# Bisection passes and last twisted factorisation: polynomial recurrences in segments of 16 rows in place of pivot recurrences over 63 rows

## The diff under test

The pivots are replaced by polynomials. The matrix is cut into 8 segments of 16 rows, 4 taken from the top down and 4 from the bottom up, and all of them run at once: for each shift and segment two solutions of p(i) = (d(i) - shift) p(i-1) - e^2 p(i-2) are carried (one with the segment's own start, one with the start that the segment before feeds in). One row is two products and a sum over 160 elements (2 solutions x 8 segments x 10 shifts), for 15 rows. Short chains of ratios then join the segments. Sign changes are counted on GpSimd for the middle rows, on VectorE for the last ones; the signs that ScalarE took before are gone. The last factorisation does the same at one shift over all 8 segments in both directions (32 elements a row), joins them in 6 steps, and works the ratios out with operations over 256 elements. The matrix is scaled by 4, and some memsets are added ahead on GpSimd.

```diff
--- before.py
+++ after.py
...
+SCALE = 4.0
+SEG = 16
+SEGS = N // SEG
+PER_DIR = SEGS // 2
+CH = 2 * PER_DIR
+CW_ROW = CH * SHIFTS
+STATE = 2 * CW_ROW
+EARLY = 4
+LAST = SEG - 1
+CHUNK = 4
+FCH = 2 * SEGS
...
+        def state(i):
+            if i < 0:
+                return before_first[:, :]
+            return seg[:, coef0 + i * STATE:coef0 + (i + 1) * STATE]
+        def direct(first, last):
+            return view(seg, coef0 + first * STATE, (STATE, last - first), (1, CW_ROW))
+        def coef(i):
+            return view(seg, coef0 - i * CW_ROW, (0, 2), (1, CW_ROW))
+        def two(t):
+            return t.rearrange("p (u c) -> p u c", u=2)
+        def three(t):
+            return t.rearrange("p (u c s) -> p u c s", u=2, s=SHIFTS)
+        def row_link(i):
+            return view(row_links, i * CH, (0, 2), (1, CH), (0, SHIFTS))
+        def coef_rows(way, first, last):
+            n = last - first
+            dst = view(seg, coef0 - first * CW_ROW + way * (CW_ROW // 2), (-CW_ROW, n), (SHIFTS, PER_DIR), (1, SHIFTS))
+            at, step = (first, 1) if way == 0 else (HALF + SEG - 1 - first, -1)
+            d = view(d_row, at, (step, n), (SEG, PER_DIR), (0, SHIFTS))
+            return dst, d, view(shifts, 0, (0, n), (0, PER_DIR), (1, SHIFTS))
...
+        def fin_coef(i):
+            return view(d_less_lam, i, (0, 2), (SEG - 1 - 2 * i, 2), (SEG, SEGS))
+        def fin_row_link(i):
+            return view(links, i, (0, 2), (SEG - 2 * i, 2), (SEG, SEGS))
+        def four(t):
+            return t.rearrange("p (u w h) -> p u w h", u=2, h=SEGS)
...
+            def late_coefs(ps):
+                gp.wait_ge(shifts_ready, ps + 1)
+                for way in range(2):
+                    dst, d, shift = coef_rows(way, EARLY, SEG)
+                    pool.tensor_tensor(dst, d, shift, ALU.subtract).then_inc(coefs_ready, 1)
+            def count_turns(ps):
+                flags = turn_flags[:, 0:CHUNK * CW_ROW]
+                gp.wait_ge(rows_ready, ps * LAST + 1)
+                then_pool(pool.tensor_scalar(turn_flags[:, CHUNK * CW_ROW:], state(0)[:, 0:CW_ROW], 0.0, None, ALU.is_lt))
+                for chunk in range(3):
+                    first = 1 + chunk * CHUNK
+                    gp.wait_ge(rows_ready, ps * LAST + first + CHUNK - 1)
+                    then_pool(pool.tensor_tensor(turns[:, :].rearrange("p (i c) -> p i c", i=CHUNK), direct(first, first + CHUNK),
+                                                 direct(first - 1, first + CHUNK - 1), ALU.mult))
+                    if chunk == 0:
+                        then_pool(pool.tensor_scalar(flags, turns[:, :], 0.0, None, ALU.is_lt))
+                        continue
+                    then_pool(pool.tensor_scalar(chunk_flags[:, :], turns[:, :], 0.0, None, ALU.is_lt))
+                    last = pool.tensor_tensor(flags, flags, chunk_flags[:, :], ALU.add)
+                    if chunk == 1:
+                        then_pool(last)
+                last.then_inc(turns_counted, 1)
+            late_coefs(0)
...
-            for ps in range(LOCAL_PASSES):
-                gp.wait_ge(early_signs, 2 * SHIFTS * (ps + 1))
-                then_pool(pool.tensor_tensor(sign_sums[:, 0:SHIFTS], sign_sums[:, 0:SHIFTS], sign_sums[:, SHIFTS:2 * SHIFTS], ALU.add))
-                then_pool(pool.tensor_scalar(sign_sums[:, 0:SHIFTS], sign_sums[:, 0:SHIFTS], 0.5, LATE - HALF + 0.0, ALU.mult, ALU.add))
-                pool.tensor_scalar(count_limits[:, :], sign_sums[:, 0:SHIFTS], row_index, None, ALU.add).then_inc(early_counted, 1)
-            gp.wait_ge(chosen_ready, 1)
-            then_pool(pool.tensor_scalar(pivots, pivots, HUGE, -HUGE, ALU.min, ALU.max))
-            then_pool(pool.tensor_tensor(pivots_v, pivots_v, chosen.unsqueeze(1).to_broadcast([N, N, SHIFTS]), ALU.mult))
-            inner = ((q_fwd, slice(0, HALF - 1)), (q_bwd, slice(HALF + 1, N)))
-            for i in range(1, SHIFTS):
-                for q_, rows_ in inner:
-                    first = pivots_v[:, rows_, 0] if i == 1 else q_[:, rows_]
-                    then_pool(pool.tensor_tensor(q_[:, rows_], first, pivots_v[:, rows_, i], ALU.add))
-            pool.tensor_copy(sign_tmp[:, 59:60], q_fwd[:, 0:1]).then_inc(pivots_chosen, 1)
+            count_turns(0)
+            late_coefs(1)
+            count_turns(1)
...
-            def early_signs_of(ps):
-                for half, (rows_, pivot) in enumerate(((slice(0, HALF - LATE), fwd_pivot), (slice(HALF + LATE, N), bwd_pivot))):
-                    act.wait_ge(pivot, ps * HALF + HALF - LATE)
-                    if half == 0 and ps > 0:
-                        act.wait_ge(early_counted, ps)
-                    for i in range(SHIFTS):
-                        at = half * SHIFTS + i
-                        A_.activation(sign_scratch[:, at * (HALF - LATE):(at + 1) * (HALF - LATE)], pivots_v[:, rows_, i], ACT.Sign,
-                                      accum_out=sign_sums[:, at:at + 1]).then_inc(early_signs, 1)
...
+            pe.wait_ge(fin_rows, LAST)
             keep_warm(*[CW] * 8)
-            pe.wait_ge(fwd_pivot, pivots0 + HALF + 1)
+            pe.wait_ge(fin_joined, 3 * (SEGS - 2))
...
+            D.tensor_scalar(A, lap, SCALE, None, ALU.mult).then_inc(a_ready, 1)
+            then(stt(y_scaled, lap[:, 0:1], SCALE, below[:, 0:1], ALU.mult, ALU.mult))
...
-            def count_negative(ps, go, factors=False, last=False):
...
-                for k in range(1, HALF):
-                    q = N - 1 - k
...
-                    if factors and k == FACTORS_AT:
+            def early_coefs():
+                for way in range(2):
+                    dst, d, shift = coef_rows(way, 0, EARLY)
+                    early = ops(D.tensor_tensor(dst, d, shift, ALU.subtract))
+                return early
+            def link_term(ps, i):
+                dve.wait_ge(rows_ready, ps * LAST + max(i - 2, 0))
+                return ops(D.tensor_tensor(three(seg_link[:, i % 2 * STATE:(i % 2 + 1) * STATE]), row_link(i), three(state(i - 2)), ALU.mult))
+            def segment_rows(ps, early):
+                done_rows = ps * LAST
+                linked = link_term(ps, 1)
+                after(early)
+                for i in range(1, SEG):
+                    if i == EARLY:
+                        dve.wait_ge(coefs_ready, 2 * ps + 2)
+                    dve.wait_ge(rows_ready, done_rows + i - 1)
+                    term, link = ops(D.tensor_tensor(two(seg_term[:, :]), coef(i), two(state(i - 1)), ALU.mult)), linked
+                    if i < LAST:
+                        linked = link_term(ps, i + 1)
+                    if ps == 0 and i == FACTORS_AT:
                         ln_factors(1, 0, NB)
-                    dve.wait_ge(fwd_pivot, ps * HALF + k)
-                    D.reciprocal(recips[:, 0:SHIFTS], pivots_v[:, k - 1, :]).then_inc(fwd_recip, 1)
-                    dve.wait_ge(bwd_pivot, ps * HALF + k)
-                    D.reciprocal(recips[:, SHIFTS:2 * SHIFTS], pivots_v[:, q + 1, :]).then_inc(bwd_recip, 1)
-                    dve.wait_ge(fwd_recip, ps * (HALF - 1) + k)
-                    stt(pivots_v[:, k, :], recips[:, 0:SHIFTS], neg_e2[:, k - 1:k], pivots_v[:, k, :],
-                        ALU.mult, ALU.add).then_inc(fwd_pivot, 1)
-                    dve.wait_ge(bwd_recip, ps * (HALF - 1) + k)
-                    stt(pivots_v[:, q, :], recips[:, SHIFTS:2 * SHIFTS], neg_e2[:, q:q + 1], pivots_v[:, q, :],
-                        ALU.mult, ALU.add).then_inc(bwd_pivot, 1)
-                dve.wait_ge(fwd_pivot, ps * HALF + HALF)
-                dve.wait_ge(bwd_pivot, ps * HALF + HALF)
-                if last:
-                    go(D.tensor_copy(edge_pivots[:, SHIFTS:2 * SHIFTS], pivots_v[:, HALF, :]))
-                    go(D.tensor_copy(edge_pivots[:, 0:SHIFTS], pivots_v[:, HALF - 1, :]))
-                go(D.reciprocal(recips[:, 0:SHIFTS], pivots_v[:, HALF - 1, :]))
-                go(stt(pivots_v[:, HALF, :], recips[:, 0:SHIFTS], neg_e2[:, HALF - 1:HALF], pivots_v[:, HALF, :],
-                       ALU.mult, ALU.add))
-                middle = slice((HALF - LATE) * SHIFTS, HALF * SHIFTS)
-                go(stt(late_flags, pivots[:, middle], 0.0, zero_flags, ALU.is_lt, ALU.add))
-                go(stt(late_flags, pivots[:, HALF * SHIFTS:(HALF + LATE) * SHIFTS], 0.0, late_flags, ALU.is_lt, ALU.add))
-                go(D.tensor_reduce(counts, late_flags.rearrange("p (k s) -> p s k", s=SHIFTS), AX_X, ALU.add))
+                    after(link)
+                    after(term)
+                    D.tensor_tensor(state(i), seg_term[:, :], seg_link[:, i % 2 * STATE:(i % 2 + 1) * STATE],
+                                    ALU.add).then_inc(rows_ready, 1)
+            def join_segments(ps):
+                dve.wait_ge(rows_ready, (ps + 1) * LAST)
+                ends_u, ends_v = coef0 + LAST * STATE, coef0 + LAST * STATE + CW_ROW
```

(165 more changed lines are left out.)

140 lines of the change are left out of this document (71 added, 69 removed).

## The program it belongs to

```python
def _L0_gnn_ref(features, A, W1, b1, W2, b2):
    deg = jnp.sum(A, axis=0) + jnp.sum(A, axis=1) - jnp.diagonal(A)
    d_inv_sqrt = jnp.where(deg > 0, jax.lax.rsqrt(deg), 0.0)
    L_norm = d_inv_sqrt[:, None] * (jnp.diag(deg) - A) * d_inv_sqrt[None, :]
    _, U = jnp.linalg.eigh(L_norm)
    h = jax.nn.relu(jnp.einsum('mn,bnd->bmd', U.T, features) @ W1 + b1)
    return jnp.einsum('nm,bmd->bnd', U, h @ W2 + b2)

h = jnp.maximum(_layernorm(x, axis=-1), 0.0)
x = x + _L0_gnn_ref(h, adj, ...)
h = jnp.maximum(_layernorm(x, axis=-1), 0.0)
x = x + _L1_gnn_ref(h, adj, ...)   # two graph products with relu, then LSTM windows of 1 to 4 rows
```

## Baseline

| what | value |
|---|---|
| time, median of 3 runs | 572.0 us |
| time of the profiled execution | 570.57 us |
| its span on the slowest core (core 2) | 567.9 us |
| VectorE busy in 305.7 to 343.0 us (first pass) | 36.82 of 37.30 us |
| VectorE busy in 343.0 to 382.9 us (second pass) | 36.29 of 39.90 us |
| VectorE busy in 382.9 to 416.8 us (factorisation) | 33.77 of 33.90 us |
| TensorE busy in 443 to 568 us (layers) | 119.23 of 125.00 us |
| TensorE's granted clock in 500 to 530 us, core 2 | 0.81 |
| the same on core 0, whose span is 557.6 us | 1.00 |

### Profiler output for the unedited kernel

One profiled execution on the slowest core, in us unless ns is written; L12 is line 12 of the kernel. 1 busy time (PEld: TensorE's weight loads), 2 busy tenths in 40 slices (PEclk: granted clock), 3 DMA queues, 4 the chain that ended last, 5 costly groups with the idle time before them and its releaser, 6 DMA issues.

```text
span 567.9 us, 11058 instructions; the slowest of 8 cores (556.1 to 567.9 us)
## 1 busy us (share of the span) xinstructions
PE 458.0 (81%) x2571; PEld 279.5 (49%) x2571; DVE 471.6 (83%) x2884; ACT 334.4 (59%) x1357; POOL 228.5 (40%) x847
## 2 busy tenths in 40 slices
PE   8998988899999999999983704630087999999996
PEld 4555555566665555555553501430036583445564
DVE  5999999999988888888889999979994854765555
ACT  3887766678887777777762336660002337765643
POOL 4477666667677777677772100007012000000000
PEclk9999999999999999999995955765579998888887
DMA  6300000000000000000000000000000000000002
GB/s 165 84 1 2 2 1 2 1 2 2 2 1 2 2 2 2 2 1 2 3 1 2 1 1 1 1 1 1 1 0 2 0 1 0 1 0 2 0 1 74
DMA packets 6105, 5.24 MB, mean 9 GB/s; under 512 B 244, under 2 KB 5016, under 8 KB 6040
## 3 DMA queue, kind: packets, MB, share of 16 engines
q1 hardware_dynamic: 6040, 4.54, 2.9%
HBM read 3.49 MB, written 1.05 MB: 8 GB/s over the span
## 4 chain that ended last, share of the span: by engine, by line
DVE 43%; PE 28%; POOL 17%; issue 7%; ACT 4%; POOLq 0%; DVEq 0%; ACTq 0%
PE bank L808 27%; DVE work L1134 14%; DVE step_cols L1134 6%; DVE grid_recip L1228 5%; POOL work L458 5%; POOL grid_next_part L445 5%; POOL late_cols L463 4%; POOL grid_pivots L447 3%; DVE work L1298 2%; DVE work L1312 1%; DVE work L1398 1%; DVE work L1400 1%; DVE work L1456 1%; ACT normal_turned L696 1%; DVE work L1306 1%
## 5 line engine op out<-in xcount | busy, mean ns | idle before, releaser
L808 PE MATMUL bank<-ones,warm_weights 128*128 128x512 f16 (+2 forms) x734 | 213.7, 367 | 39.6 <-DVE work L1134 38.5
L808 PE MATMUL bank<-work 128*128 128x1 f32 (+46 forms) x672 | 125.6, 283 | 15.7 <-DVE work L1134 8.4
L808 PEld LDWEIGHTS bank<-work 128*128 128x128 f32 x672 | 95.8, 190 | 73.5 <-DVE work L1134 49.4
L808 PEld LDWEIGHTS bank<-ones,warm_weights 128*128 128x128 f16 x734 | 83.1, 128 | 56.8 <-issue 49.1
L1134 DVE SCALAR_TENSOR_TENSOR work<-work 128x10 f32<-128x10 f32 (+6 forms) x421 | 90.3, 252 | 11.9 <-ACT work L786 11.4
L622 ACT ACTIVATE step_cols<-bank,ident_tiny,step_cols 128x1 f32<-128x1 f32 x126 | 44.3, 351 | 12.3 <-PE bank L808 0.4
L619 ACT ACTIVATE step_cols<-below,work 128x1 f32<-128x1 f32 x126 | 37.1, 295 | 23.6 <-DVE work L1298 20.5
L777 ACT ACTIVATE work<-bank,bias_cols,sign_tmp 128x256 f32<-128x256 f32 (+2 forms) x66 | 37.8, 629 | 20.0 <-PE bank L808 19.7
L808 PE MATMUL bank<-H,split_weights 128*128 128x256 f16 (+2 forms) x198 | 49.0, 406 | 0.0
L626 ACT ACTIVATE normal_turned<-work 128x126 f32<-128x126 f32 (+62 forms) x126 | 42.4, 337 | 0.0
L445 POOL TENSOR_SCALAR grid_next_part<-grid_recip,work 128x16 f32<-128x16 f32 x120 | 42.4, 353 | 0.1
(11 more groups left out here) (359 smaller groups left out, 1018.7 us busy)
## 6 DMA issues: line engine op xcount, KB each, us to landing
X<-in_x_dram SPq DMA_DIRECT2D x2, 512.0 KB, 8.3
out_dram<-X SPq DMA_DIRECT2D x4, 256.0 KB, 2.4
w<-in_L_gnn_W_dram SPq DMA_DIRECT2D x2, 64.0 KB
wg<-in_L_gnn_Wg_dram SPq DMA_DIRECT2D x2, 64.0 KB
adj_s<-in_adj_dram SPq DMA_DIRECT2D x1, 64.0 KB, 1.8
bias_rows<-in_L_gnn_b_dram SPq DMA_DIRECT2D x2, 0.5 KB
bias_rows<-in_L_gnn_bg_dram SPq DMA_DIRECT2D x2, 0.5 KB
bias_rows<-in_L_gnn_bih_dram SPq DMA_DIRECT2D x1, 8.0 KB
```

What stands on the lines that cost most here:

```text
L808: return T.matmul(dst, lhsT, rhs, start=kw.get("start", True), stop=kw.get("stop", True))
```

## A guess before measuring

The prediction took VectorE alone to bound the kernel where the change acts. From 572 us it took 52 us saved (36 in two passes, 16 in the factorisation) and added 11 us for GpSimd: 531 us, range 518 to 542.

## Timing with the edit

New time over old: 0.931, so faster.

The changed kernel takes 535.0 us (median of 10 runs, 527.85 to 538.28) against 571.0 us (median of 10, 569.55 to 577.11): the ratio is 0.931, with a 95% interval of 0.926 to 0.937. It is 36 us faster. Ratios here leave out executions in which a die ran disturbed at a lower clock; medians and lowest times are over all.

What follows compares the result with a forecast made beforehand.

Steps and rivals of the forecast that it cites:

- The price of a row: Bisection passes: three 160-element VectorE operations at an estimated 325 ns each, overlapping a little, make about 0.85 us a row.
- The sum of a pass: Each bisection pass, before GpSimd's charge: some 20.5 us; two passes at 41 us in place of 77.1 save 36 us.
- the four terms named for it: Parts of one bisection pass: 15 rows 12.7 us, coefficients 1 us, joins about 4.5 us, counting 2 us.
- GpSimd's share: Bisection passes: GpSimd's new coefficients and turn counts take 7 to 8 us a pass; 5 us a pass charged.
- The late count: First bisection pass: GpSimd's count starts late behind the sign work, charged at 1 us.
- The factorisation: Last factorisation: 17.5 us in place of 34, a saving of 16 us, with its tail staying near 5 us.
- the three terms named for it: Last factorisation: rows 7.5 us, ends and joins 5 us, 256-wide products and reciprocal 4.5 us.
- The sum of the terms: Whole kernel: 52 us saved in passes and factorisation, less 11 us for GpSimd and the late count.
- The preparation of H: ScalarE and TensorE: this work only moves earlier and should end before the factorisation does; no time put on it.

## Afterwards

### Why the prediction was right, and where it was off

The prediction was 531 us, 518 to 542, and faster; measured were 535.0 us. The main cause is the one that it names: VectorE's chain of dependent operations got shorter. The two bisection passes went from 37.2 and 39.7 us to 26.9 and 25.8 us, and the last factorisation, up to the reciprocal of the norm, from 38.9 to 21.9 us: 41.2 us in all between the slowest cores of the two profiles, 39.5 us on the mean of the eight cores. These are the three stages below. Each of the old rows took 0.53 us for two reciprocals and two sums of 10 elements, 63 times in a pass, 33 us; each new row takes 0.83 us undisturbed for three operations of 160 elements, 15 times, 12.5 us. An old operation of 10 elements took about 0.2 us and a new one of 160 elements 0.32 us, so 16 times the width costs less than twice the time.

- **The price of a row.** It was estimated at 0.85 us from operations of 292 ns at 128 and 680 ns at 512 elements, with some overlap. The row took 0.83 us, and the strided and broadcast views cost nothing on top: a 160-element operation took 318 to 324 ns where 325 had been estimated.
- **The sum of a pass.** 20.5 us were forecast without GpSimd (the four terms named for it add up to 20.2). With GpSimd's share of the work moved to VectorE the second pass took 24.0 us, of which about 4.1 us are that work, which leaves 19.9 us.
- **GpSimd's share.** 5 us a pass were charged for the time by which GpSimd holds VectorE up, from one short operation that took 2.52 us while a product of 2.74 us ran on GpSimd. It was 5.9 us in the second pass: the rows' operations averaged 378 to 464 ns beside GpSimd and 318 to 324 ns without. With one more product on GpSimd after every four rows, three a pass, the two passes grew by 3.5 us; with GpSimd's work of the passes moved to VectorE they shrank by 3.4 us in spite of about 4.1 us more work a pass. That the charge came so near is in part luck. GpSimd's work was put at 7 to 8 us a pass, 2.1 ns an element, and took 10.9 us (a product of 320 elements 0.93 us, 2.9 ns an element); VectorE paid for a little over half of it, where the charge had taken two thirds of the smaller sum. The Trainium skill, page "SBUF — State Buffer", section "SBUF: two separate sides", says that GpSimd and a VectorE operation with two inputs from SBUF take turns on one pair of ports, the one that begins first for its whole length. By that rule, the trace agrees for GpSimd's products: VectorE's operation took 0.99 us under one of 0.93 us. It agrees less for its operations of one input: under a comparison of 1.20 us, VectorE's sum took 0.31 us and its next product 0.45 us, and under one of 1.01 us a sum took 0.61 us.
- **The late count.** 1 us was charged to the first pass because GpSimd would begin its count late, behind the sign work. The first pass is 1.1 us longer than the second, but VectorE did not wait for the count: its operations stand without a gap where it is used, and with no count on GpSimd at all the first pass was still 1.3 us longer (25.3 and 24.0 us). What is extra is 0.26 us for the step from one pass to the next, which is counted to the first, the layer norm's pair of operations (0.36 us) and, for the rest, operations held up by the sign work. The size was right by luck and the reason wrong.
- **The factorisation.** 17.5 us in place of 34 were forecast up to the ratios, and 17.5 us came, though the three terms named for it add up to 17.0. Its rows took 0.53 us each where 0.5 had been put, 8.0 us together; ends and joins took 4.5 us (5), the 256-element part 4.0 us (4.5), of which the reciprocal alone is 1.75 us; 1.0 us ahead of the rows had no term. With only the factorisation changed the kernel took 551.4 us against 568.6 us; the ratio of 0.974 (0.964 to 0.984) is 9 to 20 us, which holds the 17 us of the stage.
- **Waits on other engines were the smaller part.** The old second pass ended on core 2 with a 3.2 us wait for signs from ScalarE. With these signs taken earlier in the old kernel the pass fell to 36.6 us on all cores, and the whole kernel took 0.996 of its time (0.992 to 1.000). Together with the 3.4 us by which GpSimd held up two operations at the start of the old factorisation (1.32 us in place of 0.23, and 2.52 in place of 0.22), a number from the trace alone, that is under 7 of 41 us.
- **The step that was off: everything outside the three stages was taken as unchanged.** The sum of the terms was 41 us, the stages got 41.2 us shorter between the profiled cores, and the time fell by 36 us. About 1.6 us of the difference lie in the stages themselves: the times of before were read from the one core that waited longest, and the mean gain is 39.5 us. On the slowest core the head, all that comes ahead of the first pass, was 3.1 us longer, and the tail, all behind the reciprocal of the norm, 2.4 us longer. In the head it goes with the granted clock, 0.81 between 30 and 60 us on that core and one other, which both began the first pass at 308.8 us; five cores of the same execution that had 1.00 all through the head began at 305.8 to 306.6 us, and the slowest core of before had 1.00 there. In the tail, 0.8 us lie between the reciprocal of the norm and the first operation that uses the eigenvalue row (2.1 us, 1.3 us before): TensorE had been idle for 2.8 us and ran its next products at a granted clock of 0.50, where before it had 1.00. The rest is time in the layers, where both of these cores were at 0.81; over the cores at 0.81 such tails spread from 146.3 to 148.0 us before and from 147.0 to 149.6 us after, so how much of 2.4 us is the change's is not shown. Run again later beside the kernel before, most cores of the changed kernel were 38 us faster (about 520 in place of 558 us), while in its two shortest executions the slowest of the eight, which sets the time, stood 5 to 7 us above most others; in the profiled execution its clock had fallen to 0.81 before the changed stages began. A kernel with the old passes and the old factorisation showed such a drop as well, one core 14 us late at its first pass. Whether the change makes such drops more frequent was not settled.

The preparation of H, the first product with the features, on ScalarE and TensorE behaved as forecast: it ended at 350.8 us, well ahead of the end of the factorisation's rows at 370.5 us, and VectorE never waited for it.

### What to carry to other kernels

A recurrence whose step costs mostly a fixed time per instruction is worth cutting into segments that run side by side: count the rows that depend on each other and price the wider row by the nearest widths in the trace. When the rest of the work goes to GpSimd beside such a chain, charge VectorE for most of each product of two inputs that runs there (0.67 us for one of 0.93 us here); a product of 0.49 us on VectorE can be cheaper than one of 0.93 us elsewhere that holds it up. And price the whole by the slowest core, but read the stages on all cores: stages that get 39.5 us shorter on the mean gave 36 us.

### What the runs showed of the hardware

- A product of 320 elements took 933 ns on GpSimd and 491 ns on VectorE. The Trainium skill, page "GPSIMD Engine Reference", section "4.1 Engine selection", puts GpSimd at about twice the time for elementwise work of two inputs; these runs agree, with 1.9.
- VectorE's reciprocal of 256 elements took 1.75 us, four times a product of that width (0.42 us), though at 20 elements it took 0.28 us and the product 0.17 us. Here it is the longest single operation of the new factorisation:

```profile
375.83 0.42 DVE L1639 TENSOR_TENSOR poly<-poly,poly_v 128x256 f32<-128x256 f32 x1
376.29 1.75 DVE L1640 RECIPROCAL inv_poly<-poly 128x256 f32<-128x256 f32 x1
```

- The granted clock of 0.81 was not common to the cores of a die (cores 0 to 3, 4 to 7). In the layers of the changed kernel's profile cores 0 and 1 and cores 4 to 7 had it and cores 2 and 3 had 1.00; the tails were 147.0 to 149.6 us at 0.81 and 137.5 us at 1.00, the same program in the same execution.
- Behind an idle stretch of 2.8 us TensorE on core 5 ran its next products at a granted clock of 0.50, the lower of its two levels, 1.2 GHz: three products of 512 columns took 1.46 us, 0.49 us each. Before the idle stretch the granted clock was 0.50 up to 379 us and 0.87 in 379 to 381 us. It was not so on every core: on core 4 of the same execution the stretch was 3.1 us, the clock behind it was 1.00, and the same three products took 0.83 us. The first two rows are of core 5, the last is of core 4.

```profile
374.99 5.85 PE L915 MATMUL bank<-ones,warm_weights 128*128 128x512 f16 x16 [0.79 <-DVE fin_joints L1630]
383.63 1.46 PE L915 MATMUL bank<-ones,warm_weights 128*128 128x512 f16 x3 [2.79 <-DVE small L1673]
...
383.57 0.83 PE L915 MATMUL bank<-ones,warm_weights 128*128 128x512 f16 x3 [3.14 <-DVE small L1673]
```
